# Forgetting attention: fewer row maxima ahead of the main loop, the second block's within its first steps

## What was changed

20 units instead of 34 are made ahead of the loop, which is block 0 with its turn (unit 19). Block 1 gets a distance of its own, 2 steps instead of 4. By `plan_due`, the number of units made by the end of steps 0 to 4 becomes 25, 31, 37, 53, 70, where it was 37, 45, 53, 61, 70. From step 4 on nothing changes, nor does any unit, its order, or SyncE's order.

```diff
-    LEAD, DELAY, AHEAD = 34, 3, 4
+    LEAD, DELAY, AHEAD, SECOND_AHEAD = 20, 3, 4, 2
...
         targets = [(-1, self.LEAD)]
         for b in range(1, self.BLOCKS):
             r, g, s = self.block(b)
-            n = r * self.STEPS + (2 * GT if g else 0) + s * GT * (g + 1) - self.AHEAD
+            n = r * self.STEPS + (2 * GT if g else 0) + s * GT * (g + 1) - (self.SECOND_AHEAD if b == 1 else self.AHEAD)
             targets.append((n, max(targets[-1][1], self.turns[b] + 1)))
```

## The program it belongs to

```python
scale = hd ** (-0.5)                                   # hd = 8, h = 16
q = (x @ Wq).reshape(b, n, h, hd).transpose(0, 2, 1, 3)
k = (x @ Wk).reshape(b, n, h, hd).transpose(0, 2, 1, 3)
v = (x @ Wv).reshape(b, n, h, hd).transpose(0, 2, 1, 3)
log_f = jax.nn.log_sigmoid(x @ Wf).transpose(0, 2, 1)
c = jnp.cumsum(log_f, axis=-1)
scores = jnp.einsum('bhid,bhjd->bhij', q, k) * scale
scores = scores + c[..., :, None] - c[..., None, :]
scores = jnp.where(causal, scores, NEG)
attn = jax.nn.softmax(scores, axis=-1)
out = jnp.einsum('bhij,bhjd->bhid', attn, v).transpose(0, 2, 1, 3).reshape(b, n, d)
return out @ Wo
```

## Where the time went without the edit

| | before |
|---|---|
| time, median of 3 runs | 1005.06 us (1002.75 to 1006.97) |
| the profiled execution: its time / span of its slowest core | 1002.21 / 1000.4 us |
| TensorE matmul busy | 870.0 us (87%) |
| VectorE busy | 607.9 us (61%) |
| ScalarE busy | 298.3 us (30%) |
| granted clock, mean of the cores | 0.926 to 0.943 |
| L2005, `reduce_max` of a unit, x192 | 95.3 us, mean 552 ns |
| L1875, exponentials, x96 | 74.4 us, mean 812 ns |
| L1771, scores of the units, x192 | 62.3 us, mean 364 ns |
| L1793, scores of the loop, x192 | 53.0 us, mean 350 ns |

### Its profile

One profiled execution on the slowest core, in us unless ns is written; L12 is line 12 of the kernel. 1 busy time (PEld: TensorE's weight loads), 2 busy tenths in 40 slices (PEclk: granted clock), 3 DMA queues, 4 the chain that ended last, 5 costly groups with the idle time before them and its releaser, 6 DMA issues.

```text
span 1000.4 us, 12051 instructions; the slowest of 8 cores (986.3 to 1000.4 us)
## 1 busy us (share of the span) xinstructions
PE 870.0 (87%) x4346; PEld 473.3 (47%) x4346; DVE 607.9 (61%) x1734; ACT 298.3 (30%) x460; POOL 351.6 (35%) x236
## 2 busy tenths in 40 slices
PE   6889889898978798989999999377898999999963
PEld 3455448787767543444443433143343344443431
DVE  1774597999989666563433333688568624532367
ACT  2431510000000011011443334642563563422323
POOL 0012466999888566272520000000000003434212
PEclk9997989999998999999999999779899999999876
DMA  8004200000000050000300000526040000000200
GB/s 263 12 1 117 69 0 2 1 2 2 1 1 2 1 180 1 1 0 1 110 0 1 0 1 10 98 44 82 6 143 3 1 1 1 0 1 0 85 0 6
DMA packets 15887, 31.19 MB, mean 31 GB/s; under 512 B 4323, under 2 KB 12756, under 8 KB 14420
## 3 DMA queue, kind: packets, MB, share of 16 engines
q1 hardware_dynamic: 15828, 30.42, 11.2%
HBM read 28.52 MB, written 1.70 MB: 30 GB/s over the span
## 4 chain that ended last, share of the span: by engine, by line
PE 60%; DVE 20%; POOL 10%; issue 5%; ACT 3%; DMA 2%; SPq 0%; POOLq 0%; DVEq 0%; ACTq 0%
PE banks L1419 7%; PE banks L1431 6%; DVE late_weights L2005 5%; POOL work L966 4%; PE banks L2158 4%; DVE work L866 3%; PE banks L2159 3%; PE banks L1817 3%; PE banks L1793 3%; PE banks L2202 3%; PE banks L636 3%; PE banks L621 2%; PE banks L1771 2%; PE banks L1302 2%; PE banks L1072 1%
## 5 line engine op out<-in xcount | busy, mean ns | idle before, releaser
L236 POOL TENSOR_TENSOR rstd<-variance_eps,constants 128x4 f32<-128x4 f32 (+1 forms) x17 | 16.9, 994 | 392.8 <-DVE variance_eps L220 392.8
L966 POOL TENSOR_TENSOR work<-work 128x1024 f32<-128x1024 f32 x64 | 140.9, 2226 | 7.9 <-DVE work L928 4.2
L636 PEld LDWEIGHTS banks<-constants,work 128*128 128x128 f32 x912 | 117.4, 204 | 23.8 <-issue 9.5
L636 PE MATMUL banks<-constants,work 128*128 128x128 f32 x912 | 120.0, 289 | 8.5 <-DVE work L870 5.9
L2005 DVE TENSOR_REDUCE late_weights<-banks 128x1 f32<-128x512 f32 (+3 forms) x192 | 95.3, 552 | 35.1 <-PE banks L1773 28.8
L1875 ACT ACTIVATE work<-banks 128x1024 f32<-128x1024 f32 (+3 forms) x96 | 74.4, 812 | 78.3 <-PE banks L1795 60.0
L1503 DVE TENSOR_TENSOR work<-work,banks 128x512 f32<-128x512 f32 x60 | 41.2, 688 | 83.0 <-ACT work L1477 83.0
L866 DVE SCALAR_TENSOR_TENSOR work<-banks,work 128x1024 f32<-128x1024 f32 x64 | 77.4, 1216 | 20.3 <-PE banks L708 16.6
L1771 PE MATMUL banks<-work 96*128 96x512 bf16 (+3 forms) x192 | 62.3, 364 | 14.7 <-DVE work L1961 12.8
L1419 PE MATMUL banks<-xT,expert_weights 128*128 128x512 f32 x136 | 74.8, 635 | 0.0
L1477 ACT ACTIVATE work<-banks,expert_weights 128x512 f32<-128x512 f32 x68 | 46.6, 687 | 85.5 <-PE banks L1419 85.4
(11 more groups left out here) (320 smaller groups left out, 1571.0 us busy)
## 6 DMA issues: line engine op xcount, KB each, us to landing
expert_weights<-in_e_w SPq DMA_DIRECT2D x2, 2176.0 KB
late_weights<-in_t_tw SPq DMA_DIRECT2D x1, 2048.0 KB, 7.7
work<-split_q SPq DMA_DIRECT2D x32, 64.0 KB
expert_weights<-in_t_tw SPq DMA_DIRECT2D x1, 2048.0 KB, 8.8
work<-split_k SPq DMA_DIRECT2D x8, 192.0 KB
expert_weights<-in_e_wg SPq DMA_DIRECT2D x1, 1152.0 KB, 7.0
expert_weights<-in_e_wu SPq DMA_DIRECT2D x1, 1152.0 KB, 10.6
expert_weights<-in_e_wd SPq DMA_DIRECT2D x1, 1152.0 KB, 12.5
```

Of the source, the lines that this page charges most:

```text
L636: mm = pe.matmul(net.pairs[3][:, c * P:(c + 1) * P], self.wgt[:, i % self.RING, c * P:(c + 1) * P], net.ident, start=(h == paired and c % ...
L966: pool.tensor_tensor(out=e, in0=bc(fx[:, h, :], 2, PKEYS), in1=bc(ed[:, PH + h, :], 1, PKEYS), op=ALU.mult).then_inc(net["p_pairs"], 1)
```

## A guess before measuring

The prediction took SyncE's DMA queue to bound the stretch before step 8: block 1's copy 3 to 4.5 us late, carried to the end, 1005.1 + 3.5 = 1008.5 us, range 1002 to 1013.

## Measured

Change in run time: +0.54%.

The changed kernel takes 1008.75 us in the median of 20 runs, the kernel before 1002.71 us in 20 runs beside them. The ratio is 1.0054, with a 95% interval of 1.0040 to 1.0067: some 5.4 us slower. (Disturbed runs are left out of the ratio, not of the medians.)

What follows compares the result with a forecast made beforehand.

Steps and rivals of the forecast that it cites:

- The earlier start of the exponentials: At the loop's start: exponentials begin 4 us earlier, but the gain ends in the wait for block 2's maxima.
- the mechanism ahead of unit 36: Before block 1's copy: both engines idle some 3.5 us, then more scores and values precede it, 3 to 4.5 us late.
- neither TensorE nor VectorE: First eight steps of the forgetting attention: a chain through SyncE's DMA queue ends the stretch; TensorE waits 5.5 us.
- a stretch of 33 us: From block 1's maxima copied to step 8: mostly transfers in a queue, which the change leaves as they are.
- the shift: From step 8 to the end: TensorE is nearly full, so the delay reaches the end, adding 3.5 us.
- The delay of block 1's maxima: Copy of unit 36: at 673 to 675 us against 670.2, so 3 to 4.5 us late.
- the way from there to unit 36: From block 0's maxima landing at 662: 17 units, three steps' scores and two steps' values on TensorE, 11 to 13 us.
- half clock for the first of three steps: TensorE ahead of unit 36: scores of three steps take about 4.5 us, the first at half clock.
- The likeliest case: Whole kernel: time within 0.5% of before, chance 0.53.

## Afterwards

### Why the time came out as it did, and where the prediction held

In this part, a unit is one score tile and its `reduce_max`; the units come in blocks, and each block ends with a unit that turns its maxima, which VectorE copies out and SyncE sends by DMA to the stacked queries (unit 19 for block 0, 36 for block 1, 69 for block 2). Steps 0 to 3 of the main loop need block 0's maxima, 4 to 7 block 1's, 8 to 15 block 2's. "The second round's stacks" are 2 MB of queries and keys that SyncE issues in the same queue ahead of block 2's maxima. Unless a core is named, times are means of the 8 cores of one profiled execution, behind the layer's first reduction.

**The main cause.** The changed kernel takes 1.0054 times as long (1.0040 to 1.0067), because VectorE is left idle while block 0's maxima travel to the queries and while the first steps of the loop stand ahead of its units on TensorE. Between the copies of block 0's and block 1's maxima VectorE idles 7.4 us in the mean of the cores, where it was 2.7, so block 1's maxima are copied out 4.8 us later (25.5 us against 20.7). That delay takes two roads, and both end at step 8, the first step of the loop that needs block 2's maxima. On the engines, the 33 units 37 to 69 stand ahead of step 5's scores on TensorE, with the change all in steps 3 and 4. VectorE can make up only 1.5 us there, as its idle time between units 36 and 69 was 1.4 us and is now 0.2; so unit 69 and step 5 come 3.3 us later and step 7 4.1 us later. Through the queue, SyncE issues the second round's stacks behind block 1's maxima, 4.8 us later (32.7 against 27.9), and block 2's maxima land behind them. TensorE's wait for them is about what it was, 2.9 us against 2.7, as both roads grew by about the same. Step 8 begins 4.3 us later and step 12 4.7 us later.

**Either piece of VectorE's idle time is enough.** With only the units ahead of the loop cut from 34 to 20, so that the flight of block 0's maxima is bare, block 1's maxima came 3.4 us later than before and the ratio was 1.003 (1.0004 to 1.0056). With those 34 kept and only block 1's distance cut from 4 steps to 2, VectorE idled in steps 0 to 2 instead, block 1's maxima came 3.8 us later, and the ratio was 1.0046 (1.0026 to 1.0065).

**That both roads count was shown by moving one and closing it.** With the stacks alone held back by 3.1 us and every unit where it was, the kernel before lost 3.7 us at step 8 and 0.3% of its time (1.0011 to 1.0049). With the stacks issued early in both kernels no core waits for block 2's maxima any more, and the change still costs 5.0 us: 1003.03 us against 998.07, with step 8 4.0 us later. With the early stacks the changed kernel takes as long as the kernel before had taken without them (0.9998), but the kernel before gains as much from them, so the change stays a loss.

**The earlier start of the exponentials was worth nothing.** They begin 4.6 us sooner (13.5 against 18.1), as forecast. But steps 3 and 4 must take those 33 units, so step 4 is only 1.0 us sooner and step 5 already 3.3 us later. ScalarE was not the limit; its idle time ahead of the exponentials went from 78.3 to 80.6 us while they took 74.4 us in both.

**Right: the mechanism ahead of unit 36.** The prediction had VectorE and TensorE idle for about 3.5 us while the first maxima travel, the loop starting about 13 us behind the layer's first unit, block 1's maxima 3 to 4.5 us late, and the delay carried to the end. Measured were 4.97 us of idle time on VectorE and 4.32 on TensorE on the slowest core, a loop that starts some 13 us behind the first unit there (652.4 to 665.6), and block 1's maxima 4.8 us late in the mean.

**Wrong: "neither TensorE nor VectorE" ends the stretch before step 8.** It was read from the slowest core alone, where TensorE waits 5.5 us for block 2's maxima. Even there the queue does not start late by itself: of the kernel before, VectorE's copy of unit 69 and TensorE's wait at step 8,

```profile
689.34 0.40 DVE L2002 COPY late_weights<-banks 12x512 bf16<-12x512 bf16 x1
...
703.33 1.04 PE L1793 MATMUL banks<-work 128*128 128x512 bf16 x2 [5.51 <-DMA work<-late_weights]
```

The copy ends at 689.74, and SyncE issues block 2's maxima at 689.77; on all 8 cores that issue follows the copy within 0.03 us. What the stacks hold up is the landing, 12.24 us behind the last issue. And TensorE's waits on core 0 and core 3 of the kernel before are shorter:

```profile
core 0 of [0, 1, 2, 3, 4, 5, 6, 7], span 993.4 us
...
PE banks L1793 <- DMA work<-late_weights: 0.4, 1, 0.4
```

```profile
core 3 of [0, 1, 2, 3, 4, 5, 6, 7], span 997.0 us
...
PE banks L1793 <- DMA work<-late_weights: 2.9, 1, 2.9
```

On core 0 the queue ends only 0.4 us of waiting, in the mean of the cores 2.7 us. The engines' chain stood only 3.1 us behind it: with the stacks issued early in the kernel before, step 8 came that much sooner, and not more. The prediction let the transfers alone carry the delay, over a stretch of 33 us from block 1's copy to step 8. That stretch was 30.8 us in the mean before and 30.3 after, so as the change delays both roads by about the same, the sum stayed near the truth although only one of them was in it.

**Mis-sized: the shift.** Forecast were 3.5 us, measured about 5.4. The delay of block 1's maxima was put at 3 to 4.5 us and was 4.8. Block 0's maxima landed sooner than estimated (2.9 to 3.6 us behind the end of their copy, by core, where the prediction had 3.7); what was too small is the way from there to unit 36, put at 11 to 13 us, which took 12.8 to 13.7. The prediction had half clock for the first of three steps there, and the granted clock on the slowest core was 0.50 for 6 us. From step 8 (4.3 us) to step 12 (4.7 us) the shift grows again: in the kernel before four cores keep full clock behind the wait at step 8 and take 11.4 us for these four steps, in the changed one only one core does, and the others take 12.8 to 13.1. The 0.7 us that are left to 5.4 lie within the interval of the ratio, 4.0 to 6.7 us. The predicted time, 1008.5 us, lies beside the measured 1008.75 partly by luck: it was added to a median of 1005.06 us of 3 runs, and over 20 runs the kernel before took 1002.71. The likeliest case, within half a per cent, was missed by a hair: the ratio is 1.0054 and its interval reaches to both sides of 1.005.

**Not explained by the change:** from step 28 to the last exponential the means are 53.4 us before and 55.3 after, but 55.5 in the kernel before with early stacks and 52.8 with block 1's distance changed alone. It follows TensorE's clock in that stretch: in all seven kernels a core takes 51.9 us there at a mean granted clock of 1.00 and 55.9 to 56.3 us at 0.91. Why a core loses it there stays open; a profiled execution carries some 2 us of it, so the spans of two single traces cannot be compared to better than that.

### What to carry to other kernels

Work made ahead of a loop may be hiding the flight of the very data that the loop's first step needs. Before shortening such a lead, ask what the engine off the loop's path does during the flight: if its total work up to a later deadline is fixed, what it idles at the start comes back at that deadline, but for the idle time that it had left in between (here 4.8 us late became 3.3). And read a wait on several cores: a wait for a transfer that is 5.5 us on the slowest core and 0.4 us on another has a second limit right behind it, and removing or delaying one shows only part of the price. A wait also costs more than its length where TensorE's clock falls behind it: here lifting a mean wait of 2.7 us gave 4.1 us four steps later.

### What the runs showed of the hardware

Three transfers of 4 KB (block 0's maxima, after) land 1.65 to 2.30 us behind the start of the last issue, by core: 1.69 us on core 0, where the DMA engines were nearly idle around that issue (a share of 0.01 from 657.4 to 659.4 us), and 2.14 us on the slowest core, where their share was 0.74 and 0.44 in the 2 us from 661 to 663. Block 2's three take 12.24 us (before) or 10.25 us (after) on the slowest cores when the stacks, 22 transfers with 2 MB in all, were issued ahead of them on the same queue. The Trainium skill, "DMA: Bandwidth & Descriptors", section "Queues, rings and completion order", says that each DMA engine consumes a ring's descriptors in order. The 12.24 us against 2.14 fit that. How long they wait differs by core in one execution: TensorE's wait at step 8 of the kernel before was 0.4, 2.4, 2.4, 2.9, 5.5, 3.2, 1.0 and 4.0 us on cores 0 to 7, though the stacks start within 0.7 us of each other (27.5 to 28.2 us behind the first reduction).

Issuing the second round's first stacks ahead of block 1's maxima, while SyncE had nothing to do, made the kernel before 0.5% faster (0.9932 to 0.9968); I had expected 0.1 to 0.3%.

TensorE's granted clock falls around most of its longer waits here, not around all of them: cores 1 and 2 of the kernel before, with 2.4 us at step 8, ran steps 8 to 11 at 1.00. Busy time by stretch around the start of the loop (us of the stretch, then busy time and count of TensorE, its weight loads, VectorE, ScalarE and GpSimd, and then the granted clock, the DMA share and GB/s), two stretches of the kernel after and then one of before:

```profile
665.00:671.00 6.00, 5.38 (x27) 3.39 (x29) 2.33 (x7) 2.86 (x3) 0.00 (x0) 0.50 0.00 0
671.00:678.00 7.00, 5.75 (x48) 2.46 (x46) 5.84 (x16) 2.00 (x3) 0.00 (x0) 0.98 0.00 0
```

```profile
666.20:671.20 5.00, 4.98 (x23) 2.54 (x24) 1.59 (x4) 2.57 (x3) 0.00 (x0) 0.50 0.01 2
```

After 4.3 us without work it runs the first steps of the loop at 0.50, which is 1.2 GHz, for about 6 us. The kernel before has the same, 0.50 from 666.2 to 671.2 us behind its wait of 3.7 us, so the change moved this stretch and did not add one; but it now covers scores that stand ahead of unit 36.
